# Gated linear attention with a top-2 expert layer: the order of work behind the last scan, and the last r_silu on VectorE

**Trace summary.** How to read it: one execution, slowest core, us unless ns; L and a number is a source line. 1 busy time by engine, 2 the same in 40 slices (tenths; PEclk the granted TensorE clock), 3 DMA queues, 4 the chain that set the end, 5 groups by cost and what they waited for, 6 DMA issues and landing times.

```text
span 231.6 us, 3797 instructions
## 1 busy us (share of the span) xinstructions
PE 185.0 (80%) x1167; PEld 162.3 (70%) x1167; DVE 170.2 (74%) x504; ACT 117.9 (51%) x297; POOL 112.7 (49%) x122
## 2 busy tenths in 40 slices
PE   7859897988979797978943896999999999997100
PEld 5448785867858585857742785989999899997000
DVE  4688898999999999999844404785676675754553
ACT  5667597949587795855154105633733724411000
POOL 7004170528668393938564730073474563666500
PEclk9977999999999999996785599999999999999855
DMA  4899991000000000000001124261551642201967
GB/s 104 251 251 186 207 388 43 0 0 27 23 26 14 23 23 13 23 26 23 23 26 37 47 67 109 76 177 33 180 165 40 184 107 94 85 28 43 325 199 228
DMA packets 26547, 22.72 MB, mean 98 GB/s; under 512 B 2432, under 2 KB 21776, under 8 KB 26528
## 3 DMA queue, kind: packets, MB, share of 16 engines
q1 hardware_dynamic: 24224, 18.25, 29.9%
q0 software_dynamic: 2304, 4.24, 5.6%
HBM read 11.39 MB, written 11.61 MB: 99 GB/s over the span
## 4 chain that ended last, share of the span: by engine, by line
PE 30%; DVE 30%; DMA 15%; issue 11%; ACT 9%; POOL 2%; POOLq 1%; SPq 0%; ACTq 0%; DVEq 0%
PE bank L1164 11%; DMA xe<-slots 9%; DVE state L704 9%; PE wide L1152 8%; DVE wide L691 5%; PE bank L995 3%; DVE qs L712 2%; PE bank L1139 2%; POOL slots L330 2%; DVE zg_ls L654 2%; DMA last<-y,tags 2%; DMA last_in<-last 2%; PE bank L996 2%; DVE ln_st L731 1%; DVE v_lo L669 1%
## 5 line engine op out<-in xcount | busy, mean ns | idle before, releaser
L363 POOL DMA_INDIRECT pairs<-y,tags x35 | 35.1, 1004 | 40.8 <-DVE y L904 34.7
L330 POOL DMA_INDIRECT slots<-rows,slot x32 | 31.8, 993 | 31.9 <-DVE slot L805 20.7
L309 POOL TENSOR_TENSOR qs<-state,qT 128x512 f32<-128x512 f32 x24 | 30.8, 1283 | 29.1 <-DVE state L704 28.2
L704 DVE TENSOR_TENSOR_SCAN state<-decay,wide 128x512 f32<-128x512 f32 x32 | 38.8, 1211 | 0.1
L1164 PE MATMUL bank<-w,h 128*128 128x128 f32 x320 | 37.1, 276 | 1.7 <-issue 1.7
L1164 PEld LDWEIGHTS bank<-w,h 128*128 128x128 f32 x320 | 36.6, 192 | 1.9 <-issue 1.9
L1036 PE MATMUL wide<-qs,pick 128*128 128x256 f32 x128 | 33.4, 396 | 0.0
L879 DVE TENSOR_TENSOR h<-h_relu 128x640 f32<-128x640 f32 x32 | 26.4, 824 | 4.1 <-ACT h_relu L585 3.6
L1036 PEld LDWEIGHTS wide<-qs,pick 128*128 128x128 f32 x128 | 24.6, 199 | 6.1 <-issue 3.3
L585 ACT ACTIVATE h_relu<-wide 128x640 f32<-128x640 f32 x32 | 22.3, 706 | 10.7 <-PE wide L1152 7.3
L904 DVE TENSOR_SCALAR y<-bank,tags 128x128 f32<-128x128 f32 x40 | 13.4, 349 | 18.8 <-PE bank L1164 18.8
(11 more groups left out here) (141 smaller groups left out, 387.0 us busy)
## 6 DMA issues: line engine op xcount, KB each, us to landing
slots<-empty_rows SPq DMA_DIRECT2D x8, 325.0 KB, 9.6
xe<-slots SPq DMA_DIRECT2D x8, 325.0 KB, 3.5
w<-L_ffn_c_fc SPq DMA_DIRECT2D x8, 256.0 KB, 4.3
w<-L_ffn_c_proj SPq DMA_DIRECT2D x8, 256.0 KB, 3.9
pair_in<-pairs SPq DMA_DIRECT2D x4, 512.0 KB, 5.9
pairs<-zero_rows SPq DMA_DIRECT2D x6, 320.0 KB, 8.1
last_in<-last SPq DMA_DIRECT2D x4, 256.0 KB, 3.9
out<-x SPq DMA_DIRECT2D x4, 256.0 KB, 2.7
```

What stands on the lines that cost most here:

```text
L309: nc.gpsimd.tensor_tensor(qs[:, j % 2, :].rearrange("p (e t) -> p e t", e=2), state[:, j % 2, :].rearrange("p (e t) -> p e t", e=2), qT[:, ...
L330: nc.gpsimd.indirect_dma_start(out=slots, out_offset=bass.IndirectOffsetOnAxis(ap=slot[:, q, t, c:c + 1].bitcast(u32), axis=0), in_=rows[: ...
L363: nc.gpsimd.indirect_dma_start(out=table, out_offset=bass.IndirectOffsetOnAxis(ap=tags[:, b, j, 1:2].bitcast(u32), axis=0), in_=y[:, b, j, ...
L704: nc.vector.tensor_tensor_scan(state[:, j % 2, :], decay[:, b, :], VE[j % 2], 0.0, ALU.mult, ALU.add).then_inc(S["scan_done"], 1)
```

**Timings so far.**

- median of 3 runs: 233.85 us (233.83 to 235.0)
- profiled execution: 233.31 us, span 231.6 us
- busy: PE 185.0 us (80%), PEld 162.3, DVE 170.2 (74%), ACT 117.9 (51%), POOL 112.7 (49%)
- chain that ended last: PE 30%, DVE 30%, DMA 15%, issue 11%, ACT 9%, POOL 2%
- expert matmuls in that chain: PE bank L1164 11%, PE wide L1152 8%

**Reference program.**

```python
x = L0_attn_x
# attention, with xn = layernorm(x)
q, k, v = rmsnorm(xn @ Wq), rmsnorm(xn @ Wk), rmsnorm(xn @ Wv)
g, gt = xn @ Wg, log_sigmoid(xn @ Wgt) / 16
o = scan over t of S = exp(gt) * S + k^T v, o = (q * d**-0.5) @ S      # 16 heads of 8
x = x + (silu(g) * rmsnorm(o)) @ Wo
# experts, with xf = layernorm(x)
logits = xf @ w_g.T
top_logits, top_idx = top_k(logits, 2); probs = softmax(top_logits)
rank = position of each (choice, token) in its expert, by a cumulative sum; valid = rank < capacity (640)
buf[top_idx, rank] += xf * valid
out = sum over the two choices of (relu(buf @ c_fc)**2 @ c_proj)[top_idx, rank] * probs * valid
x = x + out
```

**Patch.** Four lists are reordered for the last sequence (7). ScalarE squares its output before it writes the normed rows of sequence 6, and takes logarithm and exponential before it copies sequence 6's transposed rows. TensorE takes the mean of the squares before it transposes sequence 6's rows. VectorE computes r_silu and yT of sequence 7 before the routing of sequence 6; GpSimd no longer computes the last r_silu. VectorE's steps 8 and 9 are written out as a list.

```diff
@@ gpsimd, step
-                if within(s, SEQS):
+                if within(s, SEQS - 1):
                     norm_gate(s, b)
@@ scalar, step
                     copy_xn(s + 2, b)
+                if s == SEQS - 1:
+                    square_o(s, b)
                 if within(s - 1, SEQS):
                     normed_rows(s - 1, o, 0)
-                if within(s, SEQS):
+                if within(s, SEQS - 1):
                     square_o(s, b)
                 if within(s + 2, SEQS):
                     round_v(s + 2, b)
+                if s == SEQS - 1:
+                    log_den(s, b)
+                    norm_o(s)
                 if within(s - 1, SEQS):
                     copy_xn2(s - 1)
                 if within(s + 2, SEQS):
                     square_kv(s + 2)
-                if within(s, SEQS):
+                if within(s, SEQS - 1):
                     log_den(s, b)
                     norm_o(s)
@@ vector
+            def norm_gate(q, b):
+
+                dve.wait_ge(S["r_o"], q * 2 + 2)
+                dve.wait_ge(S["silu_ready"], q + 1)
+                nc.vector.tensor_tensor(r_silu[:, :], r_o[:, :], silu[:, b, :], ALU.mult).then_inc(S["rsilu_ready"], 1)
@@ vector, step
-                if s == SEQS:
-                    one_hot(s - 2)
...
-                if within(s - 2, SEQS) and s != SEQS:
+                if within(s - 2, SEQS):
                     one_hot(s - 2)
...
-            steps(step, SEQS)
+            for s in range(-2, SEQS):
+                step(s, s % 2, 1 - s % 2)
+
+            q = SEQS - 1
+            norm_gate(q, q % 2)
+            gate_o(q, q % 2)
+            best(q - 1)
+            best_index(q - 1)
+            one_hot(q - 1)
+            residual(q, q % 2)
+            second_stats(q)
+            second_mean(q)
+            sum_of_two(q - 1)
+            own_place(q - 1)
+            add_hot(q - 1)
+            chance(q - 1)
+            second_shift(q)
+            places(q - 1)
+            best(q)
+            best_index(q)
+            one_hot(q)
+            sum_of_two(q)
+            add_hot(q)
+            chance(q)
+            own_place(q)
+            places(q)
@@ tensor, step
                     project_kv(s + 2, b)
+                if s == SEQS - 1:
+                    mean_o(s, b)
                 if within(s - 1, SEQS):
                     transpose_xn2(s - 1, o)
-                if within(s, SEQS):
+                if within(s, SEQS - 1):
                     mean_o(s, b)
                 if within(s - 1, SEQS):
                     logits(s - 1)
```

**After the run.** Run time went down by 1.3%.

The changed kernel took 231.07 us (median; 229.79 to 232.61) against 234.01 us for the kernel before beside it: ratio 0.9873, 95% interval [0.9835, 0.9911], so 2.9 us faster with 2.1 to 3.9 us in the interval. Measured again beside other runs it took 231.26 us against 233.64 us, ratio 0.9900 [0.9843, 0.9957], 2.4 us faster. The profiled execution took 230.55 us, its span is 228.4 us.

What follows compares the result with a forecast made beforehand. A latency chain from yT through slots and scatters was taken to gate the expert stage. Gains of 0.95 us (earlier square) and 0.8 us (r_silu on VectorE) summed to 1.8 us, giving 232.1 us, range 231.3 to 232.9.

Steps and rivals of the forecast that it cites:

- a latency chain: Between last scan and first expert load: GpSimd's scatters follow one another about 1.3 us apart, and the expert stage waits for the last.
- the square placed first: ScalarE's square of the last output, at 116.37 us, should start near 115.4 us: a gain of 0.95 us.
- r_silu on VectorE: Between r_o's end and yT's start, no wait for GpSimd's scatter: 1.28 us becomes an estimated 0.45 us, a gain of 0.8 us.
- what lies between yT and the slots: Behind yT, sequence 7's residual and statistics, then sequence 6's slots on VectorE: the earlier yT was to bring the slots forward equally.
- sequence 6's one-hot and base: VectorE's routing of sequence 6: logits come somewhat later, but the one-hot is ready while TensorE projects, so nothing was charged.
- the rigid shift of the expert stage: Behind the last scatters: the expert stage should only start earlier, shifting rigidly with the 1.8 us gain.
- such a clock: First expert on TensorE left at half clock by the shifted warm-up: 5.5 us more, 237.6 us; slower given 0.04.

**Why the direction was right and the time too high.**

The main cause is the earlier start of the last eight scatters, the indirect DMAs that send the normed rows to their slots, on which the whole expert stage waits. In the profiles the first of them moved from 125.37 to 123.19 us, 2.18 us, and the first load of the experts' rows from 136.87 to 134.55 us, 2.32 us. Measured were 2.9 us (231.07 against 234.01 us) and, a second time, 2.4 us (231.26 against 233.64 us). Forecast were 1.8 us and 232.1 us, with a range from 231.3 to 232.9 us: the median fell just under it.

**What bounds the stretch.** The forecast called it a latency chain in which yT of the last sequence sets the slots and the slots set the scatters. That held (yT is the gated output that the output projection reads, r_silu the product ahead of it). With r_silu alone put back on GpSimd, yT started at 120.36 instead of 118.31 us (0.31 us of it an offset from earlier in the run), and the kernel took 233.76 us, ratio 1.0007 to the kernel before: the whole measured gain was gone. With the scatters alone held back, by 1.1 us, and all else as changed, it took 233.19 us. In both the time rose by more than the scatters moved, though (2.5 us against 1.6, and 1.9 against 1.1 us), and in both profiles the first expert ran at half clock; what that is worth comes with the second failed step.

**The two parts of the sum.** Forecast were 0.95 us from the square placed first and 0.8 us from r_silu on VectorE; they measured 1.08 us (116.37 to 115.29) and 0.79 us (from the end of r_o to yT, 1.28 to 0.49 us), and yT moved by 1.85 us. They don't simply add, though. The early norm by itself is worth almost nothing, since GpSimd is in a scatter when r_o is ready and takes the product only behind it: with the new order and r_silu on GpSimd the first of the last eight scatters started 8.71 us behind sequence 5's slots, against 8.79 us in a profile of the old order whose projection ran at full clock. With the old order on ScalarE and TensorE and r_silu on VectorE the kernel took 232.39 us, about half of the gain.

**First step that failed: what lies between yT and the slots.** The forecast moved it unchanged. It shrank by 0.33 us, since the output projection took 0.71 us instead of 1.22 us: before, TensorE had been idle for 2.36 us and the granted clock over it was 0.50, and now it follows the logits, with a granted clock of 1.00. The half clock is no fixed cost of the old order: in its three profiles, each with 2.36 us of idle time before the projection, it took 1.22, 0.92 and 0.72 us, while it took 0.71 us in all five profiles with the new order and r_silu on VectorE. The gain of 0.5 us there is partly eaten by VectorE, which is still at sequence 6's one-hot and base when the projection ends; by the forecast that had no price, and with the clock equal it has: in a profile of the old order whose projection took 0.72 us, slots came 3.76 us behind yT, against 3.94 us in the changed kernel. So the change is worth 1.66 us at the slots at equal clock (7.85 against 6.19 us behind the slots of the sequence before) and 2.18 us where the old order meets the half clock.

**Second step that failed: the rigid shift of the expert stage, and with it the width of the range.** Behind the first load the profiled executions took 94.7 us before and 93.9 us after, but 95.2 us in a second profile of the changed kernel itself. Three loads of that chain took 10.4 us in one execution and 11.7 us in the other. Besides, the first expert runs at half clock in some profiles and at full clock in others, and then takes 15.8 to 16.0 us from the first load to the fourth instead of 14.5 to 15.0 us. The two kinds don't overlap in the ten profiles at hand: the stage behind the first load took 93.2 to 95.2 us in the five with full clock in the first expert and 95.6 to 96.6 us in the five with half clock, and TensorE had waited up to 1.07 us for the first rows in the former and 1.5 to 3.1 us in the latter. The forecast had named such a clock, but only as what could turn the gain round, and at 5.5 us, four times what it cost. It had not asked whether the kernel before meets it too. The changed kernel's runs lie 2.8 us apart (229.79 to 232.61), and the interval of the ratio alone is 1.8 us wide, so a range of 1.6 us around one number was too narrow.

That the clock's rise falls at another time from one execution to the next is what the rows show: the same 36 spare instructions took 10.56 us in one profile of the changed kernel and 10.78 us in the other, and 9.80 to 10.45 us in the other four profiles with 18 spare matmuls. The granted clock rose from 0.50 to 1.00 between 3.6 and 5.6 us behind the first of them. The Trainium skill, in "TensorE: Matmul & The Clock Gate", section "What you observe", states that the transition to the fast clock varies by half a microsecond either way from run to run. The 2.0 us between the earliest and the latest rise here are twice that spread, and the measurement decides.

**What stays open.** How much of the 2.4 to 2.9 us is this clock. With three more spare matmuls ahead of the experts the kernel before took 232.55 us, ratio 0.9958 [0.9928, 0.9987], and the changed kernel 231.46 us, by the medians no faster than with 18; the distance was 1.1 us by medians and 1.9 us by ratios. In that changed kernel's profile the spare matmuls ran right up to the first expert's, and the fourth load came 15.0 us behind the first, against 14.5 to 14.6 us in the other four profiles with full clock. From these I estimate that they held the first expert up by some 0.4 us, so this pair is no clean measure of the order alone. With three fewer, on another chip and with the half clock in both profiles, the distance was 1.8 us by medians and 0.9 us by ratios. These distances lie below the 2.4 to 2.9 us of the plain kernels, which fits a changed kernel that escapes the half clock more often, but a profile shows one execution only and the intervals don't settle it. I know of nothing in the order that would have to bring it about: from the start of the spare matmuls to the arrival of the rows it is 11.5 us before and 11.4 us after.

**What to carry to other kernels.**

Where a scatter chain on one engine gates a stage, look for the small product that waits for that same engine between two scatters: an early producer is worth nothing until its consumer sits on a free engine. Price a moved stretch with the clock of the place it leaves and of the one it moves to, and look at more than one profile: the four projection matmuls after 2.36 us of idle time took 1.22 us in one execution and 0.72 us in another, and 0.71 us right behind other matmuls. And take the width of the range from how far apart runs of the kernel lie and from what the untouched rest does between two executions, not from the certainty of the sum.

**What the runs showed of the hardware.**

VectorE can stand still for GpSimd. In the kernel before, two one-hot products took 1.16 us while GpSimd computed r_silu from 119.28 to 120.02 us; in the changed kernel the same two took 0.29 us:

```profile
119.00 1.16 DVE L764 TENSOR_TENSOR hot<-expert_no,top_i 128x32 bf16<-128x32 f32 x2
```

```profile
119.48 0.29 DVE L775 TENSOR_TENSOR hot<-expert_no,top_i 128x32 bf16<-128x32 f32 x2
```

The second of the two ended just behind GpSimd's product (120.16 against 120.02 us). The Trainium skill, in "SBUF — State Buffer", section "SBUF: two separate sides", describes a port pair that VectorE and GpSimd share under an exclusive lock, which a VectorE operation with two SBUF inputs needs while GpSimd reads SBUF; these rows agree with it. It cost about 0.1 us at most, since yT waited for the same product: yT started 0.14 us behind its end, and 0.03 us behind it where r_silu was on GpSimd and no one-hot product came between.

A product of 128x256 floats took 0.74 us on GpSimd and 0.42 us on VectorE.

With 36 spare matmul instructions ahead of the experts, the granted clock rose 3.6 to 5.6 us behind the first of them in six profiles, and they took from 9.8 to 10.8 us; a warm-up of fixed length therefore ends at another distance from the work it is for.
